# Second network: probabilities normalised on ScalarE, four tables at once, no PSUM fills at the last stage's entry

### What is the reference?

```python
y = _cond_layer_norm(x, cond, s1_w[i], s1_b[i], b1_w[i], b1_b[i])   # xn*(1 + cond@sw + sb) + (cond@bw + bb)
# attention, 4 heads of 128
scores = jnp.einsum('ehd,ehd->eh', q[src], k[dst])
smax = jax.ops.segment_max(scores, src, num_segments=N)
ex = jnp.exp(scores - smax[src])
denom = jax.ops.segment_sum(ex, src, num_segments=N)
attn = ex / denom[src]
out = jax.ops.segment_sum(attn[:, :, None] * v[dst], src, num_segments=N)
x = x + out.reshape(N, D) @ wo + bo
y = _cond_layer_norm(x, cond, s2_w[i], s2_b[i], b2_w[i], b2_b[i])
x = x + jax.nn.relu(y @ m_w1[i] + m_b1[i]) @ m_w2[i] + m_b2[i]
...
# fourth network: 64 paths over 16 segments of 32 features
contrib = path_coeffs[None, :, None] * x1[:, i1, :] * x2[:, i2, :]   # x1 = x_nodes[src], x2 = edge features
edge_out = zeros.at[:, i3, :].add(contrib)
out = zeros.at[dst].add(edge_out)
```

### Which lines change?

In each block ScalarE instead of VectorE multiplies the first tile's probabilities by the reciprocal denominators and copies v's second half out of PSUM; v's bias is added there by one more matmul, a row of ones times the bias row. The four table matmuls are issued together, ahead of the projection and ahead of the second up-projection tile. The constant rows of the tables are filled by GpSimd behind the first network and not at the start, and the tables loaded after that. At the last stage's entry three fills of PSUM are left out, and the first matmul of each sum starts its bank instead. PE picks six tiles and not five, GpSimd gathers one fewer.

```diff
-BY_PE = 5
+BY_PE = 6
...
 @block.sync
-            sp.wait_ge(tab_ones, 2)
-            load_tab(0, 0)
-            load_tab(1, 0)
...
             conv_weights(LAYERS - 1)
+            sp.wait_ge(tab_ones, 2)
+            load_tab(0, 0)
+            load_tab(1, 0)
...
 @block.gpsimd
-            pool.wait_ge(angle_set, 1)
-            pool.memset(tabw[0:2 * 32, :, :], 1.0).then_inc(tab_ones, 1)
-            pool.wait_ge(tab_ones, 1)
-            pool.memset(tabw[2 * 32:4 * 32, :, :], 0.0).then_inc(tab_ones, 1)
-            pool.wait_ge(tab_ones, 2)
...
+            pool.wait_ge(ln_est, 2 * LAYERS)
+            pool.wait_ge(vn_est, LAYERS - 1)
+            pool.memset(tabw[0:2 * 32, :, :], 1.0).then_inc(tab_ones, 1)
+            pool.wait_ge(tab_ones, 1)
+            pool.memset(tabw[2 * 32:4 * 32, :, :], 0.0).then_inc(tab_ones, 1)
+            pool.wait_ge(tab_ones, 2)
             inverse_root(LN_L0_LAST)
...
 @block.scalar, block1
+                act.wait_ge(rden_set, b * 2 + 1)
+                for hd in range(HEADS):
+                    act.activation(prob[:, 0, hd, :], prob[:, 0, hd, :], ACT.Copy, scale=rden[:, hd:hd + 1]).then_inc(p_act, 1)
+                act.wait_ge(v_done, b * 2 + 2)
+                act.activation(v[:, 1, :], PS[:, 1, :], ACT.Copy).then_inc(v_act, 1)
...
 @block.tensor
-            def table(i, b, t):
+            def tables(i, b):
                 pe.wait_ge(tabw_in[i], b * 128 + 128)
-                for part in range(2):
-                    j = 2 * part + t
+                for j in (0, 2, 1, 3):
+                    t = j % 2
                     mm(PS[:, 4 + j, :], condT[strip(j), t * P:(t + 1) * P], tabw[strip(j), i, :], True, True).then_inc(tab_done, 1)
...
                 for c in range(CT):
-                    ins = mm(PS[:, 1, :], hT[:, c, P:2 * P], wbuf[5][:, c, :], c == 0, c == CT - 1)
-                ins.then_inc(v_done, 1)
-                pe.wait_ge(v_ready, b * 2 + 1)
+                    mm(PS[:, 1, :], hT[:, c, P:2 * P], wbuf[5][:, c, :], c == 0, False)
+                mm(PS[:, 1, :], ones[0:1, :], bias_of(5)[0:1, :], False, True).then_inc(v_done, 1)
+                pe.wait_ge(v_ready, b + 1)
                 for t in range(NT):
                     for hd in range(HEADS):
-                        pe.wait_ge(p_ready, b * 8 + (t * HEADS + hd + 1))
+                        pe.wait_ge(p_ready if t else p_act, b * 4 + (hd + 1))
...
-                pe.wait_ge(v_ready, b * 2 + 2)
+                pe.wait_ge(v_act, b + 1)
...
-                table(1, b, 0)
+                tables(1, b)
                 pe.wait_ge(w_in[0], b * 32 + (LAYERS + 1) * 32)
                 dense(2, oT, 0, proj_done, o_ready, b * 2)
                 turn_y(b * 2 + 1, 0, 0)
-                table(1, b, 1)
                 pe.wait_ge(w_in[1], b * 16 + LAYERS * 16)
                 up_tile(0, b * TURNED + 5)
                 turn_y(b * 2 + 1, 0, 1)
                 if not last:
-                    table(0, b + 1, 0)
+                    tables(0, b + 1)
                 up_tile(1, b * TURNED + 7)
...
-                else:
-                    table(0, b + 1, 1)
...
                     ins = pe.matmul(PS[:, t, :], hotd(j)[:, t * P:(t + 1) * P], part[SUM_AT[g]][:, j, :],
-                                    start=False, stop=True, skip_group_check=True)
+                                    start=g == 0 and j == 0, stop=True, skip_group_check=True)
...
                     ins = pe.matmul(set_bank(SETS - SETS_OF[g] + i), prods[n % 2][:, j, :], hotd(j),
-                                    start=False, stop=True, skip_group_check=True)
+                                    start=g == 0 and j == 0, stop=True, skip_group_check=True)
...
 @block.vector, block1
-                    link(dve.reciprocal(rden[:, four], den[:, four]))
-                    for hd in range(HEADS):
-                        k = t * HEADS + hd
-                        dve.tensor_scalar(prob[:, t, hd, :], prob[:, t, hd, :], rden[:, k:k + 1], None,
-                                          ALU.mult).then_inc(p_ready, 1)
-                    if t == 0:
-                        dve.wait_ge(v_done, b * 2 + 2)
-                        dve.tensor_tensor(v[:, 1, :], PS[:, 1, :], bias_of(5), ALU.add).then_inc(v_ready, 1)
+                    dve.reciprocal(rden[:, four], den[:, four]).then_inc(rden_set, 1)
+                    if t:
+                        dve.wait_ge(rden_set, b * 2 + 2)
+                        for hd in range(HEADS):
+                            k = t * HEADS + hd
+                            dve.tensor_scalar(prob[:, t, hd, :], prob[:, t, hd, :], rden[:, k:k + 1], None,
+                                              ALU.mult).then_inc(p_ready, 1)
...
 last stage's entry
-            dve.memset(PS[:, 0:NT, :], 0.0)
-            for j in range(BY_PE):
-                dve.wait_ge(picked, j + 1)
-                dve.tensor_copy(part[SOURCE_AT[0]][:, j, :], PS[:, 2 + j, :]).then_inc(picked_kept, 1)
-            dve.wait_ge(picked_kept, BY_PE)
-            dve.memset(PS[:, 2:8, 0:N], 0.0)
-            dve.memset(PS[:, 2:4, N:2 * N], 0.0)
...
             loaded = load_block(ORDER[0][0])
+            for j in range(BY_PE):
+                dve.wait_ge(picked, j + 1)
+                dve.tensor_copy(part[SOURCE_AT[0]][:, j, :], PS[:, 2 + j, :]).then_inc(picked_kept, 1)
+            dve.wait_ge(picked_kept, BY_PE)
```

More of the change, by code:

```diff
@@ L42 @@
 SPLIT_ROWS, SPLIT_TILE = 12, SIZES[-1] // 2
+assert SETS_OF[0] == SETS
 SET_AT = [sum(SETS_OF[:g]) for g in range(GROUPS + 1)]
@@ L316, in gnn_stack_kernel @@
                   "v_ready"])
+        v_act, p_act, rden_set = map(sem, ["v_act", "p_act", "rden_set"])
         sc_done, smax_ready, exp_ready, p_ready, pT_done, pT_act, pT_dve, o_done, o_ready, proj_done = map(
@@ L462, in _ @@
                 sp.dma_start(wbuf[5], w_at("wv", b + 1)).then_inc(w_in[5], 16)
-                sp.wait_ge(v_ready, b * 2 + 2)
+                sp.wait_ge(v_ready, b + 1)
+                sp.wait_ge(v_act, b + 1)
                 sp.dma_start(bias_of(5), spread(A["L1_gnn_bv"][bass.ds(b + 1, 1), :])).then_inc(w_in[5], 16)
@@ L480, in _ @@
             sp.wait_ge(v_done, 2 * BLOCKS)
-            sp.wait_ge(v_ready, 2 * BLOCKS)
+            sp.wait_ge(v_ready, BLOCKS)
+            sp.wait_ge(v_act, BLOCKS)
             load_w(5, A["L2_gnn_wc"], A["L2_gnn_bias"])
@@ L991, in _ @@
             pe.wait_ge(st_set, LN_L1_IN * 2 + 2)
-            for t in range(NT):
-                table(0, 0, t)
+            tables(0, 0)
             keep_busy(3, FILL_L1_IN[1])
@@ L1434, in _ @@
             with dve.Fori(0, BLOCKS - 1) as b:
-                steps.enter(b, 20)
+                steps.enter(b, 18)
                 block1(b, False)
```

### What does the profiler show before the change?

The page is one execution under the profiler, slowest core; times in us unless marked ns, Lnnn a source line. Parts: engine busy times, 40 slices in busy tenths (PEclk is TensorE's granted clock), DMA queues, the critical chain, the costliest instruction groups (busy, mean ns, idle before and its releaser), DMA issues.

```text
span 876.7 us, 10578 instructions
## 1 busy us (share of the span) xinstructions
PE 783.7 (89%) x2958; PEld 504.2 (58%) x2958; DVE 622.5 (71%) x1603; ACT 209.4 (24%) x436; POOL 132.4 (15%) x146
## 2 busy tenths in 40 slices
PE   5898899898898899899899899788979996996998
PEld 2555456465466665666566564476656583582673
DVE  8876576576585533534543563699999999999995
ACT  6533133123121211211211211502502403403300
POOL 7000000000001000000000000621351271250000
PEclk9899999899999899999999999899989998998999
DMA  5812322223220423433232100561542352330000
GB/s 202 303 55 102 109 106 97 108 77 127 108 103 28 152 70 115 152 112 116 108 114 108 61 1 0 183 233 37 184 121 72 112 153 82 98 109 1 0 1 24
DMA packets 39255, 88.64 MB, mean 101 GB/s; under 512 B 3906, under 2 KB 4175, under 8 KB 39215
## 3 DMA queue, kind: packets, MB, share of 16 engines
q1 hardware_dynamic: 34496, 72.71, 23.3%
q0 software_dynamic: 4720, 15.47, 5.9%
HBM read 87.12 MB, written 1.05 MB: 101 GB/s over the span
## 4 chain that ended last, share of the span: by engine, by line
PE 47%; DVE 27%; issue 16%; DVEq 7%; POOL 1%; DMA 1%; ACT 1%; ACTq 0%; SPq 0%; POOLq 0%
PE PS L744 36%; DVE big L1505 8%; PE PS L1038 5%; DVE tail L1496 4%; DVEq L1475 3%; DVE tail L1515 2%; DVE prods L1515 2%; DVEq L1479 2%; DVE h L1123 1%; PE PS L1052 1%; DVE big L1379 1%; PE PS L900 1%; PE PS L753 1%; DVEq L1505 1%; DVE big L1367 1%
## 5 line engine op out<-in xcount | busy, mean ns | idle before, releaser
L744 PE MATMUL PS<-big 128*128 128x512 f32 (+1 forms) x368 | 142.6, 541 | 0.8 <-DVE big L1394 0.7
L1496 DVE SCALAR_TENSOR_TENSOR tail<-big,coef 128x448 f32 (+3 forms) x216 | 130.8, 617 | 3.5 <-issue 3.4
L1505 DVE TENSOR_TENSOR big<-big,tail 128x448 f32 (+3 forms) x216 | 121.0, 560 | 3.8 <-DVE tail L1496 2.7
L744 PEld LDWEIGHTS PS<-big 128*128 128x128 f32 x368 | 71.0, 200 | 66.8 <-issue 56.6
L572 POOL DMA_INDIRECT big<-h_rows,src_i x59 | 78.5, 1331 | 81.9 <-PE PS L1038 61.6
L744 PE MATMUL PS<-hT,big 128*128 128x256 f32 (+1 forms) x512 | 87.0, 329 | 2.5 <-ACT hT L674 2.5
L552 POOL TENSOR_TENSOR rstd<-var,minus_half 128x1 f32<-128x1 f32 x36 | 21.6, 601 | 440.8 <-DVE var L1097 438.7
L744 PEld LDWEIGHTS PS<-hT,big 128*128 128x128 f32 x512 | 77.5, 191 | 15.3 <-ACT hT L674 5.1
L1038 PE MATMUL PS<-big,hotd_more 128*128 128x512 f32 x176 | 76.5, 592 | 0.0
L1052 PE MATMUL PS<-hotd_more,tail 128*128 128x256 f32 x256 | 58.4, 382 | 0.0
L1038 PEld LDWEIGHTS PS<-big,hotd_more 128*128 128x128 f32 x176 | 33.4, 190 | 41.6 <-issue 41.6
(11 more groups left out here) (206 smaller groups left out, 1055.6 us busy)
## 6 DMA issues: line engine op xcount, KB each, us to landing
big<-in_edge_attr_dram SPq DMA_DIRECT2D x32, 512.0 KB, 3.3
big<-in_L_gnn_vn_W_dram SPq DMA_DIRECT2D x12, 1024.0 KB, 5.2
big<-in_L_gnn_m_w_dram SPq DMA_DIRECT2D x8, 1024.0 KB, 5.0
big<-in_L_gnn_gcn_W_dram SPq DMA_DIRECT2D x7, 1024.0 KB, 5.1
big<-in_L_gnn_wv_dram SPq DMA_DIRECT2D x4, 1024.0 KB, 5.1
big<-in_L_gnn_wq_dram SPq DMA_DIRECT2D x4, 1024.0 KB, 5.4
big<-in_L_gnn_wk_dram SPq DMA_DIRECT2D x4, 1024.0 KB, 5.6
big<-in_L_gnn_wo_dram SPq DMA_DIRECT2D x4, 1024.0 KB, 5.2
```

The costliest lines, as they stand in the source:

```text
L744: return pe.matmul(o, lhsT, rhs, start=start, stop=stop)
L1496: dve.scalar_tensor_tensor(out=prod[:, slot, tiles, :], in0=xs[:, tiles, bass.ds(i1, EXT)], scalar=coef[:, row:row + 1], in1=xe[:, tiles, ...
L1505: dve.tensor_tensor(o, o, prod[:, slot, tiles, :], ALU.add)._wait_ge(path_step, max(product_at[slot], added_at[0])).then_inc(path_step, 1)
```

### How fast was the old version?

| what | value |
|---|---|
| median of 3 runs | 875.48 us (874.63 to 878.74) |
| the profiled execution: its time, its span | 878.56 us, 876.7 us |
| its mean granted TensorE clock | 0.963 |
| PE busy | 783.7 us (89%) |
| VectorE (DVE) busy | 622.5 us (71%) |
| ScalarE (ACT) busy | 209.4 us (24%) |
| GpSimd (POOL) busy | 132.4 us (15%) |
| chain that ended last | PE 47%, DVE 27%, issue 16%, DVEq 7% |

### What happened to the run time?

Change in run time: -2.4%.

The changed kernel took 856.43 us (median of 4 runs, 854.57 to 858.49) against 877.11 us for the kernel before (4 runs, 874.63 to 878.94): 20.7 us less, a ratio of 0.9761 with a 95% interval of 0.9737 to 0.9785. Two later series of the unaltered changed kernel had medians of 855.50 and 856.24 us. The forecast was 866 us, 861 to 872 us: the direction holds, the time lies outside the range, and the gain is twice the 9.8 us of the sum.

The account below looks back on a forecast made before the run. VectorE was taken to set the end of each block's softmax. VectorE 6.6 us plus clock 4.4 us, minus tables 2.4 us, plus the last stage's entry 1.2 us gave 9.8 us: 866 us, range 861 to 872 us.

Parts of the forecast that it names:

- the price of the tables: Second tile's tables (1.13 us), moved ahead of the output projection onto PE's path: a loss of 0.6 us a block, 2.4 us in all.
- The half given back: About half of the second tile's 1.13 us of tables, regained because the up-projection starts earlier.
- VectorE's share: Each block's softmax: four scalings and v's second half go to ScalarE; VectorE 1.66 us sooner, 6.6 us in four blocks.
- v's bias row: In each block v's bias becomes two PE passes, an estimated 0.9 us, mostly in time in which PE waited.
- The clock's share: Each block's aggregation: PE's 2.35 us gap shrinks to about half a microsecond, the clock should stay up; 4.4 us gained.
- The constant rows: GpSimd's fills of the tables' constant rows, said to be off the path before and after the move: zero.
- The entry: Last stage's entry: one gather fewer takes 1.25 us off, one more picked tile fits where fills were; 1.2 us gained.
- The path by which the kernel could have become slower: Clock falls anyway; tables, bias row and ScalarE's queue cost 2.5 us a block beyond VectorE's saving: 884 us; slower 0.03.

### Why was the prediction right in direction and wrong in size?

The main cause of the result lies in the four blocks of the second network, which gave 18.1 of the 21.0 us by which the two profiled executions differ. There the softmax halves (from the row maximum to the first variance behind the attention) got 12.0 us shorter, because the scaling of the first tile's probabilities and v's second half went from VectorE to ScalarE, and because PE's gap, and with it the low clock behind the gap, disappeared. The second halves (the rest of a block) got 6.1 us shorter, because the four table matmuls, issued together, take as long as one pair took alone. The forecast had 8.6 us for both together: 11.0 us for the softmax halves, close to what came, and a loss of 2.4 us for the tables. The difference of 8.5 us on the tables is most of the error.

- **The step that failed is the price of the tables.** The prediction said that the second tile's tables, moved ahead of the output projection, would stand on PE's path and lose 0.6 us a block, 2.4 us in all. It added up two pairs of 1.13 us and gave back half a pair ahead of the first up-projection. In fact each of the four table matmuls reads a strip of 18 partitions of its own, and PE ran them side by side: eight passes took 1.14 us, as long as the four passes of one pair before. So the second pair cost nothing where it went. The half given back was right (0.5 us). The move of the next block's second pair, which had stood ahead of the down-projection, was given no term at all, and it freed another 1.1 us in three of the blocks. With the pairs put back the kernel took 863.1 us instead of 856.4 us, 5.7 us of it in exactly these halves of the blocks; with all four tables on one strip the eight passes took 3.70 us and the kernel 891.5 us. The rows of the kernel before showed it already: a pair's four passes took 1.13 us, while the projection's sixteen passes of the same 512 columns took 7.13 us, 0.45 us each. Four passes one after the other would have taken 1.8 us, so they must have overlapped.
- **VectorE's share was right.** Forecast: four scalings and v's second half off VectorE's path, 1.66 us a block, 6.6 us. Measured: 6.5 us between the changed kernel (71.47 us in four softmax halves) and the kernel before with PE's gap filled with idle matmuls (77.97 us), both at full clock. This is net of v's bias row, whose two passes took 1.12 us of PE, estimated at 0.9 us.
- **The clock's share was right in mechanism, and in size by luck.** Forecast: 4.4 us because the gap in which PE idles shrinks. Measured: 4.1 us by the medians, 5.5 us by the stages of one trace each. With five idle matmuls in the 2.35 us gap of the kernel before, and nothing else changed, the granted clock behind the gap was 1.00 (2.4 GHz) in all four blocks, and the kernel went from 875.4 us to 871.3 us. With the division back on VectorE in the changed kernel the gap came back with 2.34 us, the clock fell to 0.70, 0.80 and 0.90 in three blocks, and the kernel took 870.1 us. Which block loses its clock, and how much, differs from kernel to kernel; taking half of the first block's loss for the average was a guess.
- **The constant rows held VectorE up at the start.** The prediction gave the move of GpSimd's fills and of the table loads zero, without a row for it. The stretch up to the first block's row maximum got 2.7 us shorter. While GpSimd filled, the VectorE instructions beside it (bfloat16 comparisons that build one-hot rows) took 1.0 to 1.1 us instead of 0.27 us, and the first layer norm's variance came at 24.4 us; in the changed kernel it came at 22.3 us (23.4 to 24.6 us in the five traces with the fills at the start, 22.3 to 23.2 us in the ten others). How much of it reaches the end stays open: with only the fills back at the start the kernel took 0.6 and 2.2 us longer in two series, with fills and table loads back 3 to 4 us longer, and with this part alone added to the kernel before no difference could be told (0.9989, 0.9974 to 1.0005). The first network's last six layers lie in between. They take 30.8 to 34.3 us each in the traces, mostly by how long PE's clock is low behind a wait, and that scatter is as large as the lead.
- **The entry gained less than forecast.** Forecast for the entry to the last stage, with one gather fewer and one tile more picked by PE: 1.2 us. Measured: 0.7 us between the two traces, and 0.5 us with the entry put back alone. One gather fewer took the gather off the path, but PE's sixth picked tile, copied 1.71 us behind the fifth, came in its place.

The path by which the kernel could have become slower, a clock that falls all the same and 2.5 us more a block, did not occur: the clock was 1.00 in the aggregation of all four blocks.

### What carries over to other kernels?

Look at the partitions that small matmuls read before adding up their times: here four matmuls of 18 rows on four different strips took 1.14 us together, as long as two of them, so issue such matmuls together. A wait of PE of about 2 us can cost twice, once in itself and again in the clock behind it. Take the wait away, or, where it can't go, fill it with matmuls into a bank that nobody reads. In this kernel that alone, in the first network's layers, brought 856.2 us to 853.7 us, the fastest version of the study.

### What did the runs show of the hardware that was not expected?

- The clock fell without PE idling just before: with the tables on one strip, bursts of 18-row matmuls 3.70 and 4.24 us long were followed by stretches at a granted clock of 0.69 and 0.71, with PE busy throughout. This came at five of seven such bursts; behind the other two, and behind the bursts of 1.14 us on four strips, the projection took its full-speed 7.13 us. Why the two differ is not shown.
- Behind waits of PE of only 2.09 to 2.35 us the clock was low: 0.57 and 0.61 over the next 4.0 us in two layers of the first network, 0.63 over 5.9 us in the first block of the kernel before. With the wait filled it was 1.00. But it did not fall each time, and the length of the wait alone does not tell: with the division back on VectorE, of four equal waits of 2.34 us one left the clock at 1.00, and of the six waits of 2.09 to 3.14 us in the first network of the changed kernel two did.
- A GpSimd fill of 1.05 us, which only writes, held up VectorE's bfloat16 one-hots for its whole length (1.00 to 1.12 us instead of 0.27 us).
